# A decoder layer on one core: TensorE's routed blocks written out, key projection in fp16 triples, expert weights split in place, one difference for all mixes

## The chip, the cores and the metric

One core of a Trainium2 chip runs the whole layer. The metric is device time in microseconds (us), the median of several executions. Engines: TensorE (PE; its weight loads are PEld), VectorE (DVE), ScalarE (ACT), GpSimd (POOL) and SyncE (SP), which issues most DMAs. A cell of a trace is one instruction as the hardware profiler recorded it.

## What is computed

Input x is 16 sequences of 128 tokens of 256 channels (fp32); ctx has the same shape. Three parts follow each other, each on the layer-normalised result of the one before and added to it:

```
h   = layer_norm(x);  hh = h one token later
k,v,r = (h*m + hh*(1-m)) @ W.T          # m: tm_mk, tm_mv, tm_mr; W: Wk, Wv, Wr
x   = x + sigmoid(r) * wkv(k, v) @ Wo.T
h   = layer_norm(x);  hh = h one token later
kk  = (h*cm_mk + hh*(1-cm_mk)) @ Wkey.T                 # 1024 channels
x   = x + sigmoid((h*cm_mr + hh*(1-cm_mr)) @ Wcr.T) * (silu(kk) @ Wval.T)
...
x   = x + recurrence over tokens (keys: layernorm(x), values: ctx)
...
xt  = layernorm(x);  two of 8 experts a token, by sigmoid(xt @ w_router.T)
out = sum over the chosen experts of weight * (silu(xt@wg) * (xt@wu)) @ wd
out = out + two shared experts, on every token
```

## The kernel before, in words

Eight items of two sequences (256 tokens) run through steps t (the first mix and its projections), c (the second mix, key and value projections), d (the recurrence, router and row building) and e (the two shared experts). Then 39 routed blocks of 128 rows follow, each for one expert. Every engine has its list of steps written out by hand; the lists set the order, and semaphores join them. The four lists interleave the items, so that item 7 is in t while item 3 is in e.

A mix is made as two scaled evictions per 128 channels on ScalarE (`parts`, lines 505 to 511: `h*m` and `h*(1-m)`), which VectorE adds (`mix`, line 759). Before, `c_kk` multiplies fp32 by fp32 through `project` (line 1115). The shared and routed experts multiply a high and a low fp16 part of each number: three fp16 matmuls (high by high, high by low, low by high) for one product.

The expert weights arrive as fp32 in 40 pieces of 128x960, two shared experts first. ScalarE makes the high part (`p_hi`, line 664), VectorE the low one (`p_lo`, line 770). For the two shared experts both go to `Ws`; for the eight routed ones they go to a small buffer `pair`, from there to DRAM (`store_pair`), and later back into `W` (`load_weights`, `load_last_expert`), since `W` lies over the tiles of t, c and d.

A routed block b on TensorE is `gate_up(b)` (12 matmuls of 512 columns and six of 256) and `down(b-2)` (15 of 256); the expert number of a block is read into a register (`routed`), and picks the columns of `W`. TensorE loops over groups of six blocks; in a group's first block three numbers are read after the first six matmuls, in the next four one each. SP issues the transposed loads `m_x` and `m_hT`; GpSimd adds each block's result into the output in DRAM (`add_to_out`, line 482), and waits before each add for the landing of the one before. `keep_clock` puts matmuls of constants where TensorE waits (`WARM` says how many).

## Time and profile before

| | us |
|---|---|
| Median of 3 runs | 644.56 (643.38 to 644.92) |
| The profiled execution | 645.49 |
| Its span, from the first to the last instruction | 643.7 |
| Busy: PE, PEld, DVE, ACT, POOL | 590.7, 457.2, 421.7, 378.8, 180.2 |
| Moved by DMA | 110.93 MB |

Matmuls are pipelined, so a duration in a row is longer than the distance to the next start; where this text prices a matmul or a VectorE instruction, it takes the distance between starts in a run of them that has no gap. An fp32 matmul stands as two records. A piece in square brackets at a row's end is the idle time ahead of it and what ended it.

### The profile page before, as it was taken

Reading aid. Unit: us, or ns where it says so; the run is one execution under the profiler, and the core shown is the slowest. Engines: PE = TensorE matmul, PEld = TensorE weight load, DVE = VectorE, ACT = ScalarE, POOL = GpSimd, SP = SyncE. Lnnn points to the kernel's source line nnn. Section 1 sums busy time; section 2 is a strip of 40 time slices with the busy share of each in tenths; the row PEclk is TensorE's granted clock in tenths of the full one; section 3 lists DMA queues with packets and bytes.
Section 4 is the critical chain, followed back from the end, with each engine's and each line's share of the span. In section 5 each row is a group of like instructions: output and inputs, shape, how many; then the busy total and the mean of one; then the engine's idle time right before and its main releaser. Section 6 shows DMA issues by size and latency. Waiting matters only on the chain. (4 is left out here: it accounts for less than half of the span.)

```text
span 643.7 us, 12939 instructions
## 1 busy us (share of the span) xinstructions
PE 590.7 (92%) x3909; PEld 457.2 (71%) x3910; DVE 421.7 (66%) x821; ACT 378.8 (59%) x646; POOL 180.2 (28%) x257
## 2 busy tenths in 40 slices
PE   6799889999999999999989887997999999999992
PEld 2477668888888888888978675854666665666661
DVE  3553697888889788878898797642545444545440
ACT  4796989978688877885984655321323333333320
POOL 3212343221633116310252012301232223322232
PEclk8999999999999999999999998998999999999996
DMA  6999622461254424384559969639877777777862
GB/s 216 400 413 391 262 80 63 132 178 37 85 156 156 152 83 146 132 299 148 188 197 308 347 221 310 216 83 169 121 121 118 111 120 113 119 119 119 121 104 38
DMA packets 126017, 110.93 MB, mean 172 GB/s; under 512 B 95504, under 2 KB 108688, under 8 KB 125584
## 3 DMA queue, kind: packets, MB, share of 16 engines
q1 hardware_dynamic: 118816, 100.85, 54.7%
q0 software_dynamic: 7152, 9.44, 9.0%
q8 instruction: 29, 0.48, 0.3%
q14 instruction: 20, 0.16, 0.1%
HBM read 45.19 MB, written 45.09 MB: 140 GB/s over the span
## 5 line engine op out<-in xcount | busy, mean ns | idle before, releaser
L1223 PE MATMUL psum<-xs,Ws 128*128 128x256 f16 x960 | 114.4, 275 | 8.6 <-DMA xs<-xrow 6.9
L1223 PEld LDWEIGHTS psum<-xs,Ws 128*128 128x128 f16 x960 | 94.4, 99 | 23.1 <-issue 4.8
L482 POOL DMA_INDIRECT out<-m_y,m_to x39 | 60.6, 1555 | 167.7 <-DMA out<-m_y,m_to 126.8
L1257 PE MATMUL psum<-W,m_x 128*128 x234 | 80.7, 345 | 7.8 <-issue 7.4
L1258 PE MATMUL psum<-W,m_x 128*128 x234 | 80.6, 345 | 0.0
L1259 PE MATMUL psum<-W,m_x 128*128 x234 | 80.4, 344 | 0.0
L1025 DVE TENSOR_TENSOR m_h<-m_sg,psum 128x512 f32<-128x512 f32 x39 | 26.8, 688 | 60.6 <-PE psum L1259 58.5
L1115 PE MATMUL psum<-c_mk_,aw_c 128*128 128x256 f32 x256 | 60.5, 382 | 1.6 <-DVE g_h L993 0.8
L671 ACT ACTIVATE m_sg<-psum 128x512 f32<-128x512 f32 x39 | 23.3, 597 | 62.6 <-PE psum L1259 62.6
L1257 PE MATMUL psum<-W,m_hT 128*128 x195 | 54.3, 279 | 5.9 <-DMA m_hT<-m_parts 5.9
L1122 PE MATMUL psum<-aw_c,c_st_ 128*128 128x256 f32 x256 | 58.0, 380 | 0.7 <-ACT c_st_ L581 0.7
L1249 PE MATMUL psum<-Ws,g_hi 128*128 128x256 f16 x320 | 55.5, 276 | 1.0 <-DVE g_lo L1001 1.0
L472 POOL DMA_INDIRECT rows<-xrow,r_ix x32 | 37.9, 1184 | 60.9 <-DVE xrow L955 40.7
L1259 PE MATMUL psum<-W,m_hT 128*128 x195 | 54.5, 279 | 0.0
L1258 PE MATMUL psum<-W,m_hT 128*128 x195 | 54.4, 279 | 0.0
L1115 PEld LDWEIGHTS psum<-c_mk_,aw_c 128*128 128x128 f32 x256 | 47.0, 190 | 8.9 <-issue 3.3
L1122 PEld LDWEIGHTS psum<-aw_c,c_st_ 128*128 128x128 f32 x256 | 47.5, 190 | 7.4 <-ACT c_st_ L581 1.4
L673 ACT ACTIVATE m_sg<-psum 128x128 f32<-128x128 f32 x39 | 10.8, 278 | 59.8 <-PE psum L1259 59.8
L1257 PEld LDWEIGHTS psum<-W,m_x 128*128 128x128 f16 x234 | 22.9, 98 | 30.4 <-issue 12.0
L1249 PE MATMUL psum<-Ws,g_lo 128*128 128x256 f16 x160 | 44.2, 276 | 0.0
L645 ACT ACTIVATE g_sg<-psum 128x512 f32<-128x512 f32 x40 | 24.0, 601 | 28.0 <-PE psum L1223 22.5
L1037 DVE TENSOR_SCALAR m_y<-psum,m_sum 128x256 f32<-128x256 f32 x39 | 18.9, 484 | 31.9 <-PE psum L1259 31.9
(215 smaller groups left out, 1233.8 us busy)
## 6 DMA issues: line engine op xcount, KB each, us to landing
raw<-expert_w SPq DMA_DIRECT2D x40, 480.0 KB, 4.2
rows<-zeros SPq DMA_DIRECT2D x32, 544.0 KB, 11.2
pairs<-pair SPq DMA_DIRECT2D x32, 480.0 KB, 4.8
W<-pairs SPq DMA_DIRECT2D x7, 1920.0 KB, 11.0
xin<-x SPq DMA_DIRECT2D x8, 256.0 KB, 3.4
xres<-x SPq DMA_DIRECT2D x8, 256.0 KB, 3.4
ctxin<-ctx SPq DMA_DIRECT2D x8, 256.0 KB, 3.2
out<-x SPq DMA_DIRECT2D x8, 256.0 KB, 3.2
```

The costliest lines, as they stand in the source:

```text
L472: g.indirect_dma_start(out=row_steps, out_offset=bass.IndirectOffsetOnAxis(ap=R["ix"][q % 2][:, j, m:m + 1], axis=0), in_=sent[:, m, j * E ...
L482: g.indirect_dma_start(out=out, out_offset=bass.IndirectOffsetOnAxis(ap=M["to"][at6][:], axis=0), in_=M["y"][at6 % 3][:], in_offset=None, ...
L645: act_fn(G["sg"][u % 2][:], ring[BANK[f"e_g{p}"][i]], ACT.Silu).then_inc(S["e_silu"], 1)
L671: act_fn(M["sg"][:, 0:512], pG[k], ACT.Silu).then_inc(S["b_silu"], 1)
L1025: v.tensor_tensor(M["h"][:, 0:512], M["sg"][:, 0:512], pU[k], ALU.mult).then_inc(S["b_h"], 1)
L1115: last = pe.matmul(ps[:, m * TOK:(m + 1) * TOK], w[:, c, o * P:(o + 1) * P], src[:, c, :], start=(c == 0), stop=(c == HC - 1))
L1122: last = pe.matmul(ps[:, n * H:(n + 1) * H], src[:, c, n * P:(n + 1) * P], w[:, c, :], start=(c == 0), stop=(c == inputs - 1))
L1223: last = pe.matmul(ps[:, m * TOK:(m + 1) * TOK], Ws[:, s, part, at:at + P], x_part[c], start=(c == 0 and part == 0 and x_part is high), st ...
L1249: last = pe.matmul(pE[:, n * H:(n + 1) * H], h[u % 2][:, a], Ws[:, s, part, at:at + H], start=(p == 0 and m == 0 and n == 0 and h is G["hi ...
L1257: pe.matmul(ps, x_of(0, c), w_of(0, c), start=(c == 0), stop=False)
L1258: pe.matmul(ps, x_of(0, c), w_of(1, c), start=False, stop=False)
L1259: last = pe.matmul(ps, x_of(1, c), w_of(0, c), start=False, stop=(c == inputs - 1))
```

## The change

1. Key triples: `Wkey` holds a high and a low fp16 part in the place of the fp32 weights (`key_high`, `key_low`), the mixed input is split as well (`c_khigh` on ScalarE, `c_klow` on VectorE), and `c_kk` makes three fp16 matmuls for each fp32 one.
2. Mix: ScalarE evicts h once (`turned_h`); VectorE takes one difference of h and the token before (`step_of_h`) and makes each mix with one fused step per 128 channels.
3. Weights split in place: `p_hi` and `p_lo` write to `Ws` or straight to `W`. 28 pieces (two shared experts, five routed) are split in the shared stage. The last 12 are loaded into the room of `Ws` once the shared matmuls are done, and split between the routed blocks 0 to 11. Nothing is stored to DRAM and loaded back.
4. TensorE's 39 blocks are written out without a loop; each reads the number of the next. A block waits for the pieces of its own expert. The other engines write out the first 15 blocks.
5. New lists for all engines, with new tables of banks and clock-keeping matmuls (100 for 94).

```diff
-            def parts(now, late, src, name, ready):
...
-                    act_fn(now[:, c, :].rearrange("p (n t) -> p n t", n=NS), piece, ACT.Identity, bias=mixes[:, 2, m, c:c + 1], scale=mixes[:, 1, m, c:c + 1])
-                    last = act_fn(late[:, c, :, 1:T1], piece, ACT.Identity, bias=mixes[:, 4, m, c:c + 1], scale=mixes[:, 3, m, c:c + 1])
+            def turned_h(h, src, ln, ready):
+                for c in range(HC):
+                    last = act_fn(h[:, c, :, 1:T1], src[:, c * TOK:(c + 1) * TOK].rearrange("p (n t) -> p n t", n=NS), ACT.Identity,
+                                  bias=V[ln + "_b"][c], scale=V[ln + "_g"][c])
...
+            def step_of_h(d, h, ready):
+                v.tensor_tensor(d[:].rearrange("p c n t -> p (c n) t"), h[:, :, :, 1:T1].rearrange("p c n t -> p (c n) t"),
+                                h[:, :, :, 0:T].rearrange("p c n t -> p (c n) t"), ALU.subtract).then_inc(ready, 1)
+            def mix(dst, d, h, share, ready):
+                for c in range(HC):
+                    last = v.scalar_tensor_tensor(dst[:, c, :].rearrange("p (n t) -> p n t", n=NS), d[:, c], V[share][c], h[:, c, :, 0:T], ALU.mult, ALU.add)
...
+            def p_lo(n):
+                dve.wait_ge(S["p_hi"], n + 1)
+                v.tensor_tensor(split_of(n, 1), raw_of(n), split_of(n, 0), ALU.subtract).then_inc(S["p_lo"], 1)
...
+                    for m, o in enumerate((2 * j, 2 * j + 1)):
+                        for c in range(HC):
+                            for part, x_part in ((0, 0), (0, 1), (1, 0)):
+                                last = pe.matmul(ps[:, m * TOK:(m + 1) * TOK], Wkey[:, part, c, o * P:(o + 1) * P], C["kparts"][:, x_part, c],
...
+            for n in range(EARLY_PIECES, EARLY_PIECES + PIECES):
+                load_raw(n)
+            for b in range(AT_START):
                 load_x(b + 2, (b + 2) % UNROLL)
-                load_last_expert(b)
                 turn_h(b, b % 2)
+                if EARLY_PIECES + PIECES + b < ALL_PIECES:
+                    load_raw(EARLY_PIECES + PIECES + b)
...
+                e, w = expert
+                pe.wait_ge(S["p_lo"], e * PIECES + (E_S + 1) * PIECES)
...
-            with pe.Fori(late, GROUPS - 1) as group:
-                group_of_blocks(group)
+            for b in range(GROUPS_FROM, BLOCKS):
+                w |= dict(zip(entries_of(b), gate_up(b, b % 2, w[b], entries_of(b))))
+                down(b - 2, b % 2, w.pop(b - 2))
```

TensorE near the start, from the t projections of item 1 to the value projection of item 0 (`c_mk_`, `c_kparts`: key projection; `r_ones`: clock-keeping). Before:

```order
L1115 MATMUL psum<-t_mk_,aw_t 128x256 x4
L1115 MATMUL psum<-t_mv_,aw_t 128x256 x4
L1115 MATMUL psum<-t_mr_,aw_t 128x256 x4
L1109 MATMUL psum<-ident_sb,c_hnt 128x128 x4
L1104 MATMUL psum<-r_ones 128x512 x2
L1122 MATMUL psum<-aw_t,t_g 128x256 x4
L1115 MATMUL psum<-c_mk_,aw_c 128x256 x8
L1122 MATMUL psum<-aw_c,c_mr_ 128x256 x4
L1115 MATMUL psum<-c_mk_,aw_c 128x256 x8
L1122 MATMUL psum<-aw_c,c_st_ 128x256 x8
```

And now:

```order
L1107 MATMUL psum<-r_ones 128x512 x8
L1112 MATMUL psum<-ident_sb,c_hnt 128x128 x4
L1118 MATMUL psum<-t_mk_,aw_t 128x256 x4
L1118 MATMUL psum<-t_mv_,aw_t 128x256 x4
L1118 MATMUL psum<-t_mr_,aw_t 128x256 x4
L1125 MATMUL psum<-aw_c,c_mr_ 128x256 x4
L1166 MATMUL psum<-c_kparts,aw_c 128x256 x48
L1125 MATMUL psum<-aw_t,t_g 128x256 x4
L1125 MATMUL psum<-aw_c,c_st_ 128x256 x8
```

The 16 fp32 key matmuls became 48 in fp16, in one run, and the turn of item 0's c input moved ahead of item 1's t projections.

VectorE at the same place, from the first t mix of item 1 on (`t_mk_`, `t_mv_`, `t_mr_`: mixes; `Ws`: a weight piece). Before:

```order
L760 TENSOR_TENSOR t_mk_<-t_mk_,t_latek 128x512
L760 TENSOR_TENSOR t_mv_<-t_mv_,t_latev 128x512
L760 TENSOR_TENSOR t_mr_<-t_mr_,t_later 128x512
L788 TENSOR_TENSOR t_at<-t_et,psum 128x512
L793 TENSOR_TENSOR t_at<-t_at,t_ei 128x512
L799 SCALAR_TENSOR_TENSOR t_g<-t_th,t_at 128x512
L760 TENSOR_TENSOR c_mk_<-c_mk_,c_latek 128x512
```

And now:

```order
L736 TENSOR_TENSOR t_dt<-t_ht 128x512
L741 SCALAR_TENSOR_TENSOR t_mk_<-t_dt,vec,t_ht 128x256 x2
L746 TENSOR_TENSOR Ws<-raw,Ws 128x960
L741 SCALAR_TENSOR_TENSOR t_mv_<-t_dt,vec,t_ht 128x256 x2
L741 SCALAR_TENSOR_TENSOR t_mr_<-t_dt,vec,t_ht 128x256 x2
L736 TENSOR_TENSOR c_dt<-c_ht 128x512
L741 SCALAR_TENSOR_TENSOR c_mr_<-c_dt,vec,c_ht 128x256 x2
L741 SCALAR_TENSOR_TENSOR c_mk_<-c_dt,vec,c_ht 128x256 x2
L770 TENSOR_TENSOR t_at<-t_et,psum 128x512
L821 TENSOR_TENSOR c_kparts<-c_mk_,c_kparts 128x512
```

Three additions became a difference and six fused steps, and item 0's c mix with the low part of its key input now stands around item 1's `t_at`.

SP in one of the first routed blocks (`m_x`, `m_hT`: transposed loads; `W`, `Ws`: weight pieces). Before:

```order
L317 DMA_TRANSPOSE m_x<-rows 128x4x128
L318 ISA
L318 DMA m_ends<-rows 128x2x2
L308 DMA W<-pairs 128x2x1280
L325 DMA_TRANSPOSE m_hT<-m_parts 128x10x128
```

And now:

```order
L302 DMA_TRANSPOSE m_x<-rows 128x4x128
L303 ISA
L303 DMA m_ends<-rows 128x2x2
L310 DMA_TRANSPOSE m_hT<-m_parts 128x10x128
L289 DMA Ws<-expert_w 128x960
```

The weight piece moved behind the transpose; it comes in eight blocks instead of three, and four more pieces are issued ahead of the first of these.

## Rows read from the trace of the kernel before

**Rows 1.** Busy time by stretch: length, PE, PEld, DVE, ACT, POOL, clock, DMA share, GB/s.
```profile
120.00:320.00 200.00, 200.00 (x1410) 176.51 (x1409) 167.51 (x289) 161.04 (x275) 56.29 (x95) 1.00 0.44 141
345.40:398.40 53.00, 43.48 (x385) 36.72 (x383) 43.21 (x79) 31.42 (x46) 5.38 (x13) 0.99 0.95 285
398.40:423.70 25.30, 24.13 (x193) 19.95 (x193) 15.87 (x36) 7.45 (x12) 8.73 (x8) 0.89 0.57 206
423.70:442.00 18.30, 14.92 (x81) 8.30 (x82) 6.67 (x16) 4.82 (x9) 0.00 (x0) 0.91 0.70 138
442.00:643.70 201.70, 181.55 (x1216) 119.21 (x1214) 90.92 (x218) 58.01 (x108) 60.63 (x39) 0.97 0.73 113
```

**Rows 2.** Timeline of TensorE near 205 us: start, duration, engine, line, operation, count.
```profile
204.12 1.47 PE L1223 MATMUL psum<-xs,Ws 128*128 128x256 f16 x12
205.43 1.89 PE L1115 MATMUL psum<-c_mk_,aw_c 128*128 128x256 f32 x8
207.16 1.04 PE L1223 MATMUL psum<-xs,Ws 128*128 128x256 f16 x8
```

**Rows 3.** Item 7: c_z in VectorE's timeline, the transpose in the chain of waits.
```profile
345.43 0.68 DVE L827 SCALAR_TENSOR_TENSOR c_tc<-c_tc,psum 128x512 f32<-128x512 f32 x1
...
391.02 7.24 DMA xs<-xrow
```

**Rows 4.** DMA issues by line: count, median us to landing.
```profile
m_hT<-m_parts SPq DMA_TRANSPOSE x39, 3.4
...
xs<-xrow SPq DMA_TRANSPOSE x16, 3.1
```

**Rows 5.** Line 482, the adds to the output: what ended GpSimd's waits, and landing.
```profile
  DMA out<-m_y,m_to: 126.8, 36
...
DMA to landing us min/median/max: 3.6/4.3/6.0
```

**Rows 6.** Timeline of GpSimd: the first three adds and the last one.
```profile
442.01 1.61 POOL L482 DMA_INDIRECT out<-m_y,m_to  x1 [32.68 <-DVE m_y L1037]
448.80 1.59 POOL L482 DMA_INDIRECT out<-m_y,m_to  x1 [5.17 <-DVE m_y L1037]
455.70 1.55 POOL L482 DMA_INDIRECT out<-m_y,m_to  x1 [5.32 <-DMA out<-m_y,m_to]
...
636.08 1.55 POOL L482 DMA_INDIRECT out<-m_y,m_to  x1 [2.87 <-DMA out<-m_y,m_to]
```

**Rows 7.** Timeline of TensorE: first matmuls of two blocks, and the gap.
```profile
466.84 0.38 PE L1257 MATMUL psum<-W,m_x 128*128 x1
...
471.72 0.38 PE L1257 MATMUL psum<-W,m_x 128*128 x1
...
474.39 0.39 PE L1257 MATMUL psum<-W,m_x 128*128 x1 [1.21 <-issue]
```

**Rows 8.** Timeline of VectorE: additions of 512, fused steps of 256, weight pieces.
```profile
95.57 0.68 DVE L760 TENSOR_TENSOR t_mr_<-t_mr_,t_later 128x512 f32<-128x512 f32 x1
96.17 0.69 DVE L811 TENSOR_TENSOR c_xst<-xres,x 128x512 f32<-128x512 f32 x1
96.78 0.68 DVE L760 TENSOR_TENSOR c_mk_<-c_mk_,c_latek 128x512 f32<-128x512 f32 x1
...
107.03 0.48 DVE L851 SCALAR_TENSOR_TENSOR d_dlt<-d_ot,vec,d_kTt 128x256 f32<-128x256 f32 x1
107.42 0.48 DVE L852 SCALAR_TENSOR_TENSOR d_dlt<-d_kTt,vec,d_ot 128x256 f32<-128x256 f32 x1
...
109.55 1.13 DVE L770 TENSOR_TENSOR pair<-raw,pair 128x960 f16<-128x960 f32 x1
110.60 1.15 DVE L770 TENSOR_TENSOR Ws<-raw,Ws 128x960 f16<-128x960 f32 x1
```

**Rows 9.** Head of the routed stage: SP's first transpose of h, TensorE's wait, a weight piece.
```profile
430.70 1.36 SPq L325 DMA_TRANSPOSE m_hT<-m_parts  x1
...
437.78 0.28 PE L1257 MATMUL psum<-W,m_hT 128*128 x1 [2.71 <-DMA m_hT<-m_parts]
...
442.33 0.55 SPq L308 DMA_DIRECT2D W<-pairs  x1
```

More of the change, by code:

```diff
@@ L52 @@
 GROUPS = BLOCKS // UNROLL
[L53 to L63 removed]
+EARLY = E_S + 5
@@ L1075, in _ @@
+            e_h(3)(7); e_lo(2)(7); e_h(4)(7); e_lo(3)(7); e_lo(4)(7); e_base(7)
+            for b in range(AT_START):
                 gate(b, b % 2)
@@ L1277, in gate_up, with down @@
                 return read
-            def down(b, k, w):
+            def down(b, k, expert):
+                w = expert[1]
                 if not isinstance(b, int) or b > 1:
```

545 lines of the change are left out of this document (264 added, 281 removed).

## The prediction

> **What bounds the kernel now.** I read the busy time by stretch first, then the matmuls in order of time, then the end of the chain of waits, then the waits of GpSimd.
>
> The execution has two stages. The shared stage (eight items through the steps t, c, d and e) ends at 423.7 us, where TensorE's first routed matmul stands; the routed stage (39 blocks) takes the rest. From 120 to 320 us TensorE is busy 200.0 of 200 us, VectorE 167.5 and ScalarE 161.0 [rows 1]: the order of TensorE's work sets the pace there, with VectorE 84% full behind it. An fp32 matmul of 256 columns stands as two records; eight records take 207.16 - 205.43 = 1.73 us, 0.433 us a matmul, while twelve fp16 matmuls take 1.31 us, 0.109 each [rows 2].
>
> Then the last item is late. From its c_z at 345.4 us to its first shared matmul at 398.4 lie 53.0 us, in which TensorE is busy 43.5 [rows 1, 3]; the last link is the transpose of its rows, 7.24 us [rows 3] where the median is 3.1 [rows 4], with the DMA engines at 0.95 [rows 1]. After it the granted clock is 0.89 over 25.3 us [rows 1]: TensorE had waited, and part of the stretch runs at the lower level (1.2 of 2.4 GHz).
>
> In the routed stage TensorE looks like the bound, and the chain gives it most of the time, but the end is tied by something else as well. Each block's result is added to the output in DRAM by one DMA, and each add waits until the one before has landed: 36 of 39 waits of GpSimd there end on that landing, 126.8 us in all, and one add needs 3.6 to 6.0 us to land [rows 5]. From the third add (455.70) to the last (636.08) lie 180.4 us, 5.01 us an add [rows 6]. TensorE's block takes 471.72 - 466.84 = 4.88 us, plus a gap of 1.21 us once in six blocks, at the place where three expert numbers are read [rows 7], so 5.08 a block. Two chains of nearly equal pace: whoever shortens one meets the other.
>
> **The change part by part.** The sum is made against the profiled execution (645.49 us, of which the span is 643.7 and 1.8 lies around it); the median of the runs, 644.56, lies 0.9 below it.
>
> Key triples. 128 fp32 matmuls at 0.433 us (55.4) become 384 fp16 matmuls at 0.109 (41.9): -13.5 us of TensorE, all ahead of the last item's c_z. In the new order 72 more shared matmuls stand ahead of that point (984 for 912, +7.8 us) and 13 fewer clock-keeping ones of 512 columns (59 for 72, at twice 0.109: -2.8). Load ahead of c_z of item 7: -8.5 us. It counts in full while TensorE is the full engine.
>
> Against it stands VectorE. The new mix is one difference of 512 (0.61 us from start to start) and, for t, six fused steps of 256 at 0.39 [rows 8] for three additions of 0.61: 2.95 for 1.83, +1.1. For c it is one difference, four fused steps and the low part of the key input, 2.78 for 1.22, +1.6. That is +2.7 us an item, +22 in eight, and two pieces of the key weights (+2.3). Twelve of the 40 weight pieces at 1.05 us [rows 8] leave for the routed stage: -12.6. Net +11.5 us in the shared stage. Before item 7's c_z there are 20 pieces for 32, so the early items, where only 8 pieces stand, carry the growth. ScalarE loses ten evictions of 256 an item in t and six in c against one new copy of 512; that costs nothing, and it gives back order, since mix and keys no longer queue behind twelve evictions. I take -8.5 for the way to c_z; bounds -16 (the first items gain latency as well) and 0 (VectorE takes it all).
>
> Item 7 from c_z to its first shared matmul. Stores and reloads of the split weights (32 stores, ten loads) are gone, so the transpose should come down from 7.24 to about the median of 3.1 [rows 3, 4]: -4. VectorE splits five pieces there before and after, but has six fewer other instructions: -2. What is late next is VectorE's own run of scans, products and reciprocal. I take -6, bounds -9 and 0.
>
> The last item's shared work. The low clock may go if TensorE waits less; 25.3 us at 0.89 would be 22.5 at full clock [rows 1]. I take half, -1.5, bounds -3 and +1.
>
> The head of the routed stage, 423.7 to the first add at 442.0. The first transpose of h waits behind a 640 KB piece of weights, 430.70 to 437.78 [rows 9], against a median of 3.4 [rows 4]. SP now issues that transpose first, but four raw pieces precede it: -4, bounds -5.5 and -1.
>
> The blocks. Written out, TensorE's blocks should follow each other at 4.88 us: 39 read one number each, as four blocks of six do now without a gap. That takes TensorE below the adds (4.88 against 5.01), so the adds set the pace: 38 periods of 5.01 are 190.4 us, against 194.1 from 442.0 to 636.1 [rows 6], -3.7. But eight raw pieces of 480 KB now come in at one a block. The one period that shows an add beside such a piece (640 KB, issued at 442.33 [rows 9], followed by the add of 448.80) is 6.90 us [rows 6], 1.9 over the mean. So +0 to +1.9 each for eight adds; I take the middle, 0.9, +7.2, as the pieces are smaller and do not always coincide. Net +3.5, bounds -4 and +11. ScalarE's and VectorE's added piece (some 1.0 us each) lies in their idle time: from 442 us they are busy 58.0 and 90.9 of 201.7 [rows 1]; if that cover failed, 12 blocks would lose at most 1.0 us each, which the adds would hide in part.
>
> Here a rule speaks against the change. The Trainium skill (DMA: Bandwidth & Descriptors, section on latency and other measured facts) says that the fixed part of a DMA is mostly the trip to HBM, which is 0.2 us on average and 2 us under high load. By it each add beside a raw piece would be 1.8 us longer, 14.4 us for eight instead of my 7.2, and the sum 7 us higher, which is still inside the forecast's own range. The trace agrees in direction: landings run from 3.6 to 6.0 us [rows 5].
>
> After the last add nothing changes (7.6 us).
>
> Sum: -8.5 - 6 - 1.5 - 4 + 3.5 = -16.5 us. 645.5 - 16.5 = 629.0 for an execution like the profiled one, 628 on the scale of the median.
>
> **Rivals.**
> 1. The adds are no bound, they only follow TensorE. For: the first two adds shown wait for VectorE's result, not for a landing [rows 6]. Against: 36 of 39 waits end on the landing. Then the blocks gain the five gaps of 1.2 us [rows 7], 6 in all, and pay no contention: -8.5 - 6 - 1.5 - 4 - 6 = -26, 619 us.
> 2. VectorE takes the gain of stage one. For: 84% busy before, and early items have +2.7 us each. Against: the pieces leave those items. Then the first term is 0 and the second keeps only the transpose: 0 - 4 - 1 - 4 + 3.5 = -5.5, 639 us.
> 3. The other side: VectorE sets the pace of the whole shared stage. The difference, the fused steps and the low part lie on the path of each item from turned rows to t and c matmuls, and all 11.5 us of added work appear: +11.5 - 4 + 1 - 4 + 3.5 = +8, 652 us. It decides where VectorE passes about 92% of a stretch in which TensorE now shows gaps. Against: 0.84 is its share now, and the pieces leave the same items.
> 4. The change does not shorten the blocks: each block pays for its register read what the head pays now (1.21 us). Then blocks of 6.1 us, 38 of them 231 us, pass the adds by 33 us: 662 us. It begins to count at 0.13 us a block and eats the whole forecast at 0.65. Against: single reads show no gap now.
>
> **How the numbers follow.** Forecast (618 to 637 us) 0.56; rival 1 (and all below 618) 0.12; rival 2, 0.16; rival 3, 0.08; rival 4, 0.03; 0.05 for no difference, where small parts cancel. A measurement of this kernel tells 0.3% (1.9 us) from no change. Faster: 0.56 + 0.12 + 0.16 = 0.84; same 0.05; slower 0.11. The likeliest case's own range is 618 to 637; adding the terms' bounds, and most of rivals 1 and 2, gives 612 to 643 for 8 in 10.
>
> **What would show it.** Right: key matmuls at 0.109 us and no gap on TensorE between 120 and 300 us; item 7's transpose near 3 us; routed blocks at 4.88 us without the 1.2 us gap; first add 14 to 15 us after the first routed matmul; adds 5.0 us apart (6 in the first eight), each waiting for the one before, and GpSimd falling further behind TensorE block by block, with TensorE done 15 us or more before the end. Wrong: gaps on TensorE in the shared stage that end on VectorE's mix or low part (rivals 2 and 3); blocks over 5 us with the adds waiting for VectorE's result (rival 4); adds that speed up with TensorE (rival 1).

## The result and the profile after

| | before | after |
|---|---|---|
| Median, 20 executions each (us) | 644.67 (642.18 to 648.67) | 643.55 (636.44 to 652.17) |
| The profiled execution | 645.49 | 645.34 |
| Its span | 643.7 | 643.6 |

The ratio after to before is 0.9949, with an interval of 0.9924 to 0.9974: some 3.3 us faster. It is taken over the executions in the chip's fast state (two of after's, 650.68 and 652.17 us, are slow ones), so it is not the ratio of the medians. The forecast was 628 (612 to 643): a gain of the right sign, a fifth of the size, and half a microsecond outside the range. Cut at the marks of the prediction's sum, the two profiled executions stand so (the pair shows none of the 3.3 us; executions of after spread over 16 us):

| Stretch (us) | before | after | forecast | found |
|---|---|---|---|---|
| (i) start to item 7's c_z | 345.4 | 346.4 | -8.5 | +1.0 |
| (ii, iii) c_z to the first routed matmul | 78.3 | 70.1 | -7.5 | -8.2 |
| (iv) to the first add | 18.3 | 17.75 | -4 | -0.55 |
| (v) first add to the last | 194.07 | 201.64 | +3.5 | +7.6 |
| after the last add | 7.62 | 7.67 | 0 | 0 |

The mark c_z is the VectorE step that multiplies an item's gate with its value projection, near the end of its step c. The marks come from timelines (start, duration, engine, line, operation, count, and in brackets the idle time ahead and what ended it). VectorE, after, at c_z of item 7, which answers to [rows 3]:

```profile
346.44 0.69 DVE L826 SCALAR_TENSOR_TENSOR c_tc<-c_tc,psum 128x512 f32<-128x512 f32 x1 [1.76 <-PE psum L1125]
```

TensorE, after, at the first routed matmul:

```profile
416.54 0.39 PE L1276 MATMUL psum<-W,m_x 128*128 x1 [1.69 <-issue]
```

GpSimd, after: the first two adds and the last, beside [rows 6]:

```profile
434.29 2.48 POOL L463 DMA_INDIRECT out<-m_y,m_to  x1 [29.41 <-DVE m_y L1036]
441.88 1.59 POOL L463 DMA_INDIRECT out<-m_y,m_to  x1 [5.11 <-DMA out<-m_y,m_to]
...
635.93 1.55 POOL L463 DMA_INDIRECT out<-m_y,m_to  x1 [3.04 <-DMA out<-m_y,m_to]
```

TensorE reaches the routed blocks 7 us earlier and GpSimd the first add 7.7 us earlier, and yet the last add comes at the same time. The adds' own line, after, beside [rows 5]:

```profile
  DMA out<-m_y,m_to: 105.2, 29
  DVE m_y L1036: 50.5, 7
...
DMA to landing us min/median/max: 3.5/4.2/6.7
```

Of 39 adds 29 wait for a landing, of the same length as before.

Busy time by stretch, after (columns as in [rows 1]: length, PE, PEld, DVE, ACT, POOL, granted clock, DMA share, GB/s):

```profile
60.00:120.00 60.00, 49.70 (x269) 39.59 (x266) 49.93 (x93) 42.10 (x66) 25.00 (x42) 0.89 0.32 108
120.00:320.00 200.00, 196.20 (x1507) 172.75 (x1508) 176.17 (x315) 136.24 (x213) 56.44 (x91) 1.00 0.22 64
345.40:398.40 53.00, 48.89 (x424) 40.70 (x423) 46.25 (x85) 32.93 (x46) 9.99 (x14) 1.00 0.24 77
398.40:416.40 18.00, 13.83 (x100) 9.70 (x98) 9.03 (x19) 3.60 (x6) 4.95 (x6) 0.91 0.25 75
442.00:643.60 201.60, 176.49 (x1171) 113.86 (x1169) 96.17 (x219) 62.74 (x112) 59.41 (x38) 0.96 0.79 118
```

And before, the early stretch, which the prediction had not asked for:

```profile
60.00:120.00 60.00, 54.10 (x282) 43.09 (x282) 47.72 (x85) 55.81 (x95) 23.92 (x40) 1.00 0.44 158
```

From 120 to 320 us TensorE is nearly as full as before. From 60 to 120 us it is 4.4 us less busy and its clock is 0.89, where before it was 1.00. That is where the first term was lost: from c_z of item 0 to c_z of item 1 lie 30.5 us before and 41.1 after. From c_z of item 1 to that of item 7 lie 255.9 before and 250.0 after, a gain of 5.9; and c_z of item 0 comes 3.6 us earlier. (Seven kernels, after, a_two, a_sp, a_two_sp, a_nolate, a_spread and a_y6, have the same code up to there: in their profiles c_z of item 0 lies between 55.4 and 58.7 us and that of item 7 between 344.8 and 349.1, so such a figure is good to some 2 us.) The same columns from the start to item 7's c_z, before and after:

```profile
0.00:345.43 345.43, 326.65 (x2041) 273.02 (x2043) 265.10 (x475) 277.14 (x472) 105.43 (x197) 1.00 0.55 189
0.00:346.44 346.44, 322.44 (x2222) 271.14 (x2223) 284.55 (x527) 226.14 (x352) 105.64 (x201) 0.98 0.37 130
```

TensorE is busy 4.2 us less, where the sum had 8.5, and idle 24.0 us for 18.8, for which the sum had nothing.

TensorE, after, in that place:

```profile
74.56 1.12 PE L1112 MATMUL psum<-ident_sb,t_hnt 128*128 128x128 f32 x4 [3.99 <-ACT t_hnt L507]
76.01 7.80 PE L1166 MATMUL psum<-c_kparts,aw_c 128*128 128x256 f16 x48 [0.34 <-DVE c_kparts L821]
```

TensorE waits 4.0 us for ScalarE's normalised rows, and the 48 key matmuls behind them take 7.80 us. At 0.109 each they would take 5.2. The first half of them runs at 0.213, the lower of the two clock levels (1.2 of 2.4 GHz): the granted clock is 0.51 from 76.01 to 81.10 us and 1.00 behind it.

### The profile page after: what moved, and what is told of

Its sections match the earlier page's. It is cut to its first block, busy times and chain, and to the rows that moved or that the text cites. A ratio compares the mean times of both kernels' runs of the same rounds, so it can differ in the third digit from the quotient of the medians.

```text
span 643.6 us, 12950 instructions
## 1 busy us (share of the span) xinstructions
PE 583.9 (91%) x4043; PEld 448.6 (70%) x4043; DVE 450.1 (70%) x875; ACT 336.0 (52%) x532; POOL 181.8 (28%) x257
## 4 chain that ended last, share of the span: by engine, by line
DMA 28%; PE 11%; DVE 8%; issue 7%; ACT 2%; POOL 1%; POOLq 1%; SPq 0%; DVEq 0%; ACTq 0%
DMA out<-m_y,m_to 27%; PE psum L1125 3%; PE psum L1268 2%; PE psum L1238 2%; PE psum L1166 2%; DMA raw<-expert_w 1%; DVE d_ndt L883 1%; DVE W L746 1%; DVE g_lo L1000 1%; DVE g_h L992 1%; ACT W L653 1%; PE psum L1107 1%; PE psum L1276 1%; PE psum L1278 1%; PE psum L1277 1%
## 5 line engine op out<-in xcount | busy, mean ns | idle before, releaser
L1238 PE MATMUL psum<-xs,Ws 128*128 128x256 f16 x960 | 113.0, 274 | 1.2 <-DVE g_h L992 0.9
L463 POOL DMA_INDIRECT out<-m_y,m_to x39 | 62.0, 1590 | 170.6 <-DMA out<-m_y,m_to 105.2
L453 POOL DMA_INDIRECT rows<-xrow,r_ix x32 | 35.9, 1122 | 75.3 <-DVE xrow L954 43.2
L1166 PE MATMUL psum<-c_kparts,aw_c 128*128 128x256 f16 x384 | 45.9, 281 | 1.0 <-DVE t_at L770 0.7
L1166 PEld LDWEIGHTS psum<-c_kparts,aw_c 128*128 128x128 f16 x384 | 38.4, 101 | 8.1 <-DVE t_at L770 1.0
```

The lines of the kernel that those rows point to most:

```text
L453: g.indirect_dma_start(out=row_steps, out_offset=bass.IndirectOffsetOnAxis(ap=R["ix"][q % 2][:, j, m:m + 1], axis=0), in_=sent[:, m, j * E ...
L463: g.indirect_dma_start(out=out, out_offset=bass.IndirectOffsetOnAxis(ap=M["to"][at6][:], axis=0), in_=M["y"][at6 % 3][:], in_offset=None, ...
L1166: last = pe.matmul(ps[:, m * TOK:(m + 1) * TOK], Wkey[:, part, c, o * P:(o + 1) * P], C["kparts"][:, x_part, c], start=(c == 0 and part == ...
L1238: last = pe.matmul(ps[:, m * TOK:(m + 1) * TOK], Ws[:, s, part, at:at + P], x_part[c], start=(c == 0 and part == 0 and x_part is high), st ...
```

## The experiments

All ratios are against the kernel before, with 95% intervals. c0-c1 is the time from c_z of item 0 to that of item 1. Head is the time from the first routed matmul to the first add, and adds that from the first add to the last; all three come from the one profiled execution of each kernel.

| Kernel | Ratio | Median | c0-c1 | Head | Adds |
|---|---|---|---|---|---|
| before | 1 | 644.67 | 30.5 | 18.3 | 194.1 |
| after | 0.9949 (0.9924 to 0.9974) | 643.55 | 41.1 | 17.8 | 201.6 |
| a_fp32 | 1.0104 (1.0045 to 1.0163) | 651.96 | 40.8 | 15.5 | 203.6 |
| a_relief | 0.9875 (0.9836 to 0.9915) | 638.37 | 40.9 | 16.4 | 200.5 |
| a_mix | 0.9943 (0.9905 to 0.9982) | 643.32 | 41.3 | 18.2 | 202.1 |
| a_order | 1.0075 (1.0015 to 1.0136) | 650.32 | 47.2 | 15.4 | 197.0 |
| a_keys | 0.997 (0.9938 to 1.0002) | 642.08 | 43.0 | 15.2 | 199.2 |
| a_warm | 0.996 (0.9933 to 0.9988) | 643.54 | 42.9 | 15.4 | 199.3 |
| a_two | 0.9892 (0.9853 to 0.9931) | 638.41 | 40.7 | 15.9 | 197.5 |
| b_two | 1.000 (0.997 to 1.0029) | 645.44 | 30.5 | 16.6 | 197.3 |
| a_sp | 0.9928 (0.9873 to 0.9982) | 641.45 | 40.7 | 18.4 | 197.1 |
| a_two_sp | 0.9787 (0.9741 to 0.9833) | 631.39 | 42.4 | 18.1 | 186.6 |
| b_two_sp | 0.9954 (0.9928 to 0.998) | 642.67 | 30.5 | 17.5 | 194.6 |
| a_nolate | 0.9884 (0.9851 to 0.9918) | 639.49 | 40.6 | 14.4 | 200.3 |
| a_spread | 1.0004 (0.998 to 1.0028) | 645.58 | 40.6 | 14.3 | 207.8 |
| a_sp_warm | 0.9894 (0.9841 to 0.9947) | 641.30 | 40.6 | 17.9 | 195.5 |
| a_all | 1.0451 (1.0405 to 1.0497) | 675.01 | 41.4 | 14.4 | 239.5 |
| a_y6 | 0.9966 (0.9935 to 0.9997) | 643.80 | 40.7 | 15.3 | 203.0 |
| a_all_y6 | 0.9967 (0.9935 to 1.0) | 644.94 | 44.2 | 14.8 | 206.0 |
| a_ks_y6 | 0.9911 (0.9878 to 0.9944) | 639.23 | 41.3 | 18.6 | 195.7 |

One caution first. In seven of these kernels (after, a_fp32 to a_warm) the routed stage is the same code, and from the first routed matmul to the last add they took 212.4 to 220.3 us in their profiles, 216.7 on average. So a difference of some 4 us there between two single profiles tells nothing, and small effects need the timed ratios.

### The shared stage: keys, VectorE, order

**a_fp32: the keys in fp32 again, all else as after.**

```diff
-        Wkey = aw_c[:, HC * H:HC * H + HC * FF].bitcast(F16).rearrange("p (a c n) -> p a c n", a=2, c=HC)
+        Wkey = weight_of(aw_c, HC * FF, HC * H, HC)
...
-            p_hi(2); c_hn(0); p_hi(3); c_h(0); t_q(1); t_e(1); c_khigh(0); t_tanh(1); c_tanh(0); c_silu(0)(0); c_silu(1)(0)
+            p_hi(2); c_hn(0); p_hi(3); c_h(0); t_q(1); t_e(1); t_tanh(1); c_tanh(0); c_silu(0)(0); c_silu(1)(0)
```

> The changed kernel with the key product put back to fp32 matmuls (no splitting of the key weights and of the key input); everything else as changed. Theory T, TensorE is the full engine on the way to the last item's c_z: 128 matmuls at 0.433 us for 384 at 0.116, +10.8 us of TensorE, so c_z of item 7 comes 7 to 11 us later than 346.3 and the end 6 to 10 us later. Rival, the chain of the items through VectorE, GpSimd and ScalarE sets c_z: less than 3 us later, and the early gaps of TensorE are filled by the longer matmuls.

VectorE, a_fp32, at c_z of item 7:

```profile
356.89 0.69 DVE L821 SCALAR_TENSOR_TENSOR c_tc<-c_tc,psum 128x512 f32<-128x512 f32 x1 [1.77 <-PE psum L1120]
```

10.4 us later than in after, and the whole is 1.55% of 645, 10 us, slower. So the key triples alone are worth 10.4 us where 13.5 stood. And with the fp32 keys c0-c1 is still 40.8, while c_z of item 1 to that of item 7 takes 256.7, as before (255.9). So the new order without the triples costs 11.5 us, of which 10.3 fall between c_z of items 0 and 1: that interval is the place of the loss.

Not all of it is waiting. In TensorE's list before, item 3's t projections stand behind item 1's value projection (`c_kv0(1); c_kv1(1); t_k(3)`); in the new one they stand ahead of its end (`t_k(3); t_r(3); c_kv0(1); t_v(3); d_yT(0); c_kv1(1)`), and so inside this interval. The interval in before and in a_fp32 (the first figure behind the length is TensorE's busy time):

```profile
59.01:89.52 30.51, 27.86 (x129) 21.57 (x128) 24.29 (x38) 28.80 (x52) 12.53 (x16) 1.00 0.62 239
59.45:100.22 40.77, 33.37 (x153) 27.06 (x152) 34.10 (x61) 24.95 (x38) 16.01 (x27) 0.96 0.39 143
```

TensorE is busy 5.5 us longer and idle 4.75 us longer. The busy part is mostly that moved work. It is gone from behind the interval, but the order puts more shared matmuls there (the +5.0 of the sum), so that stretch is no shorter than before. The idle part, and the lower clock behind it, are what the sum left out.

**a_relief and a_mix: less work on VectorE.** a_relief copies the high part for the low part of an early piece (0.41 us for 1.15, 28 times), so the products lack the low part; a_mix makes one mix for t and one for c and uses it in the place of the others.

```diff
-                v.tensor_tensor(split_of(n, 1), raw_of(n), split_of(n, 0), ALU.subtract).then_inc(S["p_lo"], 1)
+                if n < EARLY_PIECES:
+                    v.tensor_copy(split_of(n, 1), split_of(n, 0)).then_inc(S["p_lo"], 1)
```

> The changed kernel with VectorE relieved in the shared stage: the low part of the 28 early weight pieces is a plain fp16 copy of the high part instead of a subtraction (the routed and shared products are off by the low part). Theory B, VectorE took the gain of the key triples: the gaps of TensorE between 60 and 120 us shrink by half or more, c_z of the last item comes 5 to 9 us earlier than 346.3, the first routed matmul as much earlier than 416.4, and the end follows by 5 to 9 us. Rival B', the order of the in-order queues (ScalarE's and GpSimd's part of the normalisations) holds the first items: c_z of the last item and the end move by less than 2 us.

```diff
-            t_stats(0); decay_rows(); p_lo(0); p_lo(1); t_d(0); t_mix("k")(0); t_mix("v")(0); t_mix("r")(0); key_low()
+            t_stats(0); decay_rows(); p_lo(0); p_lo(1); t_d(0); t_mix("k")(0); key_low()
```

> The changed kernel with VectorE relieved of about as much mixing as the change added: t computes one of its three mixes and uses it for all three products, c one of its two (v and r of t are off), some 2.6 us less an item. Theory B, VectorE's added mixing costs the first items: the time from c_z of item 0 to that of item 1 falls from 41.0 us to 36 to 38, TensorE's gaps of 2.4 and 4.4 us at 66 and 70 us halve, c_z of item 7 comes 4 to 7 us earlier and the end follows. Rival, the gaps come from the place of item 3's turn in TensorE's order, ahead of item 1's keys: the interval stays above 40 us and c_z of item 7 moves by less than 2 us.

What TensorE waited for from 60 to 85 us (total us, times, longest), a_relief:

```profile
PE psum L1115 <- ACT t_hnt L507: 3.5, 1, 3.5
```

And a_mix:

```profile
PE psum L1117 <- ACT t_hnt L511: 4.2, 1, 4.2
```

With VectorE relieved the wait is still there and still ends on ScalarE, and c0-c1 does not move (40.9 and 41.3). VectorE's load is not what holds this place. a_relief does gain as a whole, but behind c_z of item 7 (which comes at 345.4): from there to the first routed matmul it takes 66.1 us instead of 70.1 (68.4 to 70.1 in the seven kernels named above), where VectorE splits its last early pieces.

**a_order, a_keys, a_warm: the place itself, moved.** a_order puts ScalarE's normalised rows (`t_hn(3)`) ahead of two pieces and the statistics for them earlier on VectorE. a_keys lets TensorE do the key matmuls before it turns those rows. To get there it also splits their input earlier on ScalarE and VectorE and uses another PSUM bank. a_warm is to keep TensorE's clock with 18 more constant matmuls in the wait.

```diff
-            d_hn(0); d_kT(0); c_tanh(1); d_relu2(0); d_relu1(0); d_exp1(0); p_hi(5); p_hi(6); d_exp2(0); t_xn(3); t_hn(3)
+            d_hn(0); d_kT(0); c_tanh(1); d_relu2(0); d_relu1(0); d_exp1(0); t_xn(3); t_hn(3); p_hi(5); p_hi(6); d_exp2(0)
```

> The changed kernel with three steps of item 3 put ahead in their queues: its row statistics ahead of item 0's scan on VectorE, its two normalisations ahead of two weight pieces and an exponential on ScalarE. Theory B', the order in these queues holds the first items: TensorE's gap of 4.4 us at 70 us falls under 2, c_z of items 1 and 2 come 2 to 4 us earlier, c_z of item 7 and the end 1 to 3 us earlier. Rival: the gap turns up again in the next step, and c_z of item 7 moves by less than 1 us.

```diff
-            d_turn(0); c_cr(1); t_o(2); t_turn(3); c_kk(0)(1); c_kk(1)(1); c_kk(2)(1); c_kk(3)(1); t_k(3); t_r(3); c_kv0(1)
+            d_turn(0); c_cr(1); t_o(2); c_kk(0)(1); c_kk(1)(1); c_kk(2)(1); c_kk(3)(1); t_turn(3); t_k(3); t_r(3); c_kv0(1)
```

> The changed kernel, whole, with item 1's key matmuls put ahead of item 3's turn in TensorE's order (their input is split ahead of item 0's exponentials and scan on ScalarE and VectorE, one PSUM bank is another, 8 clock-keeping matmuls stand ahead of the keys for 6 ahead of the turn). Theory O, the place of item 3's turn costs the first items: TensorE no longer waits 4.4 us at 70 us, the 24 key matmuls there run at 0.109 instead of 0.213, c_z of items 1 to 7 and the first routed matmul come 3 to 5 us earlier than in the changed kernel (c_z of item 1 at most 38 us after that of item 0, instead of 40.6 to 41.3), and the end 2 to 4 us. Rival, a wait of the same length turns up in the next step: the interval stays above 40 us.

```diff
-WARM = dict(t_turn={0: 25, 1: 2, 3: 6}, t_k={0: 7}, t_o={0: 6}, c_turn={0: 8}, d_turn={0: 5}, d_yT={7: 6}, e_down1={6: 9}, e_u3={7: 6}, down={0: 8, 1: 6, 2: 6})
+WARM = dict(t_turn={0: 25, 1: 2, 3: 24}, t_k={0: 7}, t_o={0: 6}, c_turn={0: 8}, d_turn={0: 5}, d_yT={7: 6}, e_down1={6: 9}, e_u3={7: 6}, down={0: 8, 1: 6, 2: 6})
```

> The changed kernel with 24 clock-keeping matmuls for 6 ahead of item 3's turn, where TensorE waits 4.4 us and then runs 24 key matmuls at 0.213 us instead of 0.109. Theory K, the lower clock after that gap is part of what the first items lose: the key matmuls there run at 0.109, c_z of item 1 and of item 7 come 2 to 3 us earlier, the end too. Rival: the added matmuls only delay the turn, or the next wait takes what they give: c_z of item 7 within 1 us.

TensorE's waits from 60 to 85 us in a_order:

```profile
PE psum L1107 <- DVE x L787: 5.5, 1, 5.5
```

TensorE's timeline in a_keys:

```profile
70.97 5.41 PE L1166 MATMUL psum<-c_kparts,aw_c 128*128 128x256 f16 x48 [1.53 <-DVE c_kparts L821]
76.93 0.63 PE L1112 MATMUL psum<-ident_sb,t_hnt 128*128 128x128 f32 x4 [0.55 <-ACT t_hnt L507]
84.46 3.54 PE L1118 MATMUL psum<-t_mk_,aw_t 128*128 128x256 f32 x8 [6.90 <-ACT c_st_ L565]
```

All three missed. In a_order the wait turned up earlier and on VectorE (5.5 us), and c0-c1 grew to 47.2. In a_keys the key matmuls do run at full clock (5.41 us) and the wait for the rows is 0.55, but the next matmuls wait 6.9 us for a PSUM bank that ScalarE's silu frees: the rival of that run. In a_warm the key matmuls still took 7.07 us. None of the kernels with the new order brought c0-c1 below 40.6; all of them have the moved t projections in it. What is shown is that it is neither the fp32 or fp16 form of the keys nor VectorE's load. Which position in the new lists costs the idle time stays open: moving one of them only moved the wait, to VectorE in a_order and to ScalarE's silu in a_keys. The chain of waits of a_fp32 passes this place:

```profile
67.95 1.16 DVE d_ot L838
...
71.60 0.68 DVE t_st L724 x2
...
74.92 0.80 POOL t_rr L421
75.72 0.95 ACT d_ext L595
76.67 0.99 ACT t_xnt L492 x2
...
78.64 1.12 PE psum L1107 x4
```

So the wait that ends on ScalarE's rows goes back through GpSimd's part of the normalisation to item 3's statistics on VectorE (`t_st`), which stand in its list behind item 0's scan (`d_ot`). As far as this chain shows, the wait hangs on the order in three engines' lists.

### The routed stage: three chains of nearly equal pace

The prediction knew two chains, the adds and TensorE. The third is SyncE, which issues three loads in each block. Its waits in after from 450 to 620 us (the issuing queue's own view; total, times, longest):

```profile
SPq L239 <- DVE m_parts L1030: 1.0, 1, 1.0
```

In 170 us SyncE waits once. It is full with issuing, at 5.16 us a block (from m_x to m_x, mean of 29). The Trainium skill (Perfetto Trace Analysis, section "What "DMA-bound" means") names the issuing engine's sequencer, beside the DMA engines, as one of the things on which a DMA-bound kernel is bound, and gives a track solid with DMA slices as its sign. The trace agrees in part: the queue has 1.0 us of waits in 170 at a DMA share of 0.79, but its track is not solid (in the rows of a_two below the three issues of a block fill some 3.3 of 5.1 us).

Before shows the same in the same 170 us, at 5.09 us a block:

```profile
SPq L229 <- PE psum L1259: 0.7, 3, 0.3
```

So the third chain could be read ahead of the change. Five kernels take the chains apart, in after and in before.

**a_two, b_two: two chains of adds.** Odd blocks' adds go to a second buffer that nobody reads (the output lacks them), so each add waits only for the last but one.

```diff
-                    wait_apart(pool, (S["acc_out"], b * 16))
-                g.indirect_dma_start(out=out, out_offset=bass.IndirectOffsetOnAxis(ap=M["to"][at6][:], axis=0),
-                                     in_=M["y"][at6 % 3][:], in_offset=None, compute_op=ALU.add).then_inc(S["acc_out"], 16)
+                    wait_apart(pool, (S["acc_out"][k], (b - k) * 8))
+                g.indirect_dma_start(out=(out, out2)[k], out_offset=bass.IndirectOffsetOnAxis(ap=M["to"][at6][:], axis=0),
+                                     in_=M["y"][at6 % 3][:], in_offset=None, compute_op=ALU.add).then_inc(S["acc_out"][k], 16)
```

> The changed kernel; the adds of odd blocks go to a second buffer in DRAM that nobody reads, so each add waits only for the add two blocks earlier (the output lacks the odd blocks). Theory A, the chain of adds binds the whole routed stage after the change: the adds follow VectorE's results by about 0.8 us from first to last, TensorE runs its blocks at 4.88 us without the small gaps, the last add starts at about 434.2 + 38 x 4.88 + 3 = 623 us instead of 635.8, and the kernel is 11 to 14 us faster than the changed kernel as it stands. Rival, the adds only follow: the last add moves by less than 2 us. Second rival, two adds in flight slow each other on one queue: landings of 6 to 8 us instead of 4.2, and half of the gain or less.

> The same edit on the kernel before. Theory A': before the change the two chains were nearly equal, the adds at 5.11 us a block and TensorE at 5.08 with its gaps, so freeing the adds brings little: 1.5 to 4 us, and the adds then follow VectorE's results by 0.8 us instead of 2 to 3. Rival, the adds bound the kernel before as hard as after: 8 us or more. Rival, the adds bound nothing before: no change within 1 us.

GpSimd's waits at the adds in a_two, 434 to 640 us:

```profile
POOL out L466 <- DVE m_y L1039: 100.8, 29, 5.0
```

Now the adds wait for VectorE, as they should when nothing holds them. Yet they come 5.20 us apart, and the kernel gains 3.7 us on after where 11 to 14 stood in the expectation; in before (b_two) there is nothing. The chain of waits of a_two says who took over (the page's shares of the span by engine):

```profile
PE 19%; SPq 15%; DVE 8%; issue 8%; DMA 4%; ACT 4%; POOL 1%; POOLq 0%; DVEq 0%; ACTq 0%
```

In after that line reads:

```profile
DMA 28%; PE 11%; DVE 8%; issue 7%; ACT 2%; POOL 1%; POOLq 1%; SPq 0%; DVEq 0%; ACTq 0%
```

The 28% of DMA, nearly all of it the adds' landings, have given way to 15% on SyncE's queue, which had none. SyncE in a_two, its timeline of two blocks and a half:

```profile
500.27 1.85 SPq L311 DMA_TRANSPOSE m_hT<-m_parts  x1
503.52 1.21 SPq L303 DMA_TRANSPOSE m_x<-rows  x1
504.93 0.42 SPq L304 DMA_DIRECT2D m_ends<-rows  x1
505.62 1.64 SPq L311 DMA_TRANSPOSE m_hT<-m_parts  x1
508.61 1.22 SPq L303 DMA_TRANSPOSE m_x<-rows  x1
510.02 0.43 SPq L304 DMA_DIRECT2D m_ends<-rows  x1
510.66 2.35 SPq L311 DMA_TRANSPOSE m_hT<-m_parts  x1
```

From 450 to 620 us it waits 5.1 us in two places, none of them here. Between the rows stand the program's register reads, branches and semaphores, which do not count as busy.

**a_sp, a_two_sp, b_two_sp: SyncE relieved.** The load of `m_ends`, and the wait before it, go to ScalarE's queue; the other two kernels do this beside the two chains of adds.

```diff
-                if not isinstance(b, int) or b >= UNROLL:
-                    wait_apart(sp, (S["b_sum"], b - UNROLL + 1))
...
-                sp.dma_start(M["ends"][at6][:], row_ends[bass.ds(at * P, P)]).then_inc(S["b_ends"][at6], 16)
...
+            def load_ends(b, at6):
+                if not isinstance(b, int) or b >= UNROLL:
+                    wait_apart(act, (S["b_sum"], b - UNROLL + 1))
+                at = act.value_load(block_rows[0:1, bass.ds(b, 1)], min_val=0, max_val=E_R * TILES - 1)
+                act.dma_start(M["ends"][at6][:], row_ends[bass.ds(at * P, P)]).then_inc(S["b_ends"][at6], 16)
```

> The changed kernel with one of the three DMA issues of each routed block, the small load of row ends, moved from SyncE to ScalarE with a register read of its own (SyncE has shown no wait in the routed stage and 5.1 to 5.3 us of issuing a block). Theory S, SyncE, the adds and TensorE are three chains of nearly one pace: SyncE falls to about 4.6 us a block, but the adds still wait for each other at about 5.1 us, so the end moves by no more than 4 us. Rival S', SyncE alone sets the pace and the adds only follow it: blocks of 4.9 us and an end 7 to 10 us earlier.

> Both edits together, on the changed kernel: the adds of odd blocks in a second buffer that nobody reads (the output lacks them), and the load of row ends issued by ScalarE. Theory S: with both chains out of the way TensorE sets the pace at 4.88 to 4.98 us a block; from first to last add 186 to 190 us where the two chains alone took 197.5, and the kernel 7 to 11 us faster than with the second buffer alone (638.4). Rival, TensorE's own register reads cost 0.2 us or more a block once they are written out: 5.1 us a block or more, and no more than 3 us won.

> The kernel before with both relieving edits: the adds of odd blocks in a second buffer that nobody reads (the output lacks them), and the load of row ends issued by ScalarE. Theory S with the looped blocks: TensorE is then the bound, at 4.85 us a block and a gap of 1.0 to 1.7 us in each six, 5.05 to 5.1 in the mean, and the kernel gains no more than 3 us where the changed kernel gained 12 by the same edits. Rival, writing the blocks out is worth nothing: the looped blocks run at 4.85 too, and the kernel gains 7 us or more.

GpSimd's waits in a_sp:

```profile
POOL out L460 <- DMA out<-m_y,m_to: 132.5, 37, 6.1
```

With SyncE alone relieved, 37 of 39 adds wait for a landing: the adds are the bound, at 4.92 us apart after the first eight, and the gain on after (1.4 us by the ratios) can't be told from none. With both relieved, a_two_sp, GpSimd's waits:

```profile
POOL out L463 <- DVE m_y L1054: 126.8, 32, 29.7
```

And SyncE's, 450 to 620 us:

```profile
SPq L240 <- DVE m_parts L1048: 23.1, 26, 3.4
```

Both wait for VectorE now, which waits for TensorE; the chain of waits is 35% PE, and after the first eight the adds come 4.84 us apart, the 4.88 of TensorE's block that the prediction had worked out. From the first add to the last it is 201.6 in after, 197.5 and 197.1 with one chain relieved, 186.6 with both. The two in the middle lie within the 197.0 to 203.6 of the seven kernels with one routed code, the last 10 us below all of them. In the timed ratios one relieved chain gives 3.7 or 1.4 us on after, both give 10.4. That is the mark of two chains that stand side by side.

In before the second buffer alone gives 197.3 and both edits 194.6, for 194.1, and no more than 0.5% in time. What holds b_two_sp shows in TensorE's waits, 442 to 612 us:

```profile
PE psum L1277 <- issue: 7.3, 6, 1.4
```

These are the gaps of [rows 7], one in six blocks. In a_two_sp the same view has:

```profile
PE psum L1294 <- DMA m_hT<-m_parts: 0.7, 2, 0.4
PE psum L1294 <- issue: 0.2, 1, 0.2
```

So writing the blocks out does remove the gaps, as the prediction had it, and is worth about 8 us in these two profiles (194.6 to 186.6), but only to a kernel in which neither the adds nor SyncE hold TensorE.

### The head and the late pieces

**a_nolate, a_spread.** a_nolate leaves the 12 late pieces out. a_spread loads all of them, but one a block from block 0 on, none ahead of the first transpose of h, and splits each two blocks later.

```diff
-            for n in range(EARLY_PIECES, EARLY_PIECES + PIECES):
-                load_raw(n)
...
-                if EARLY_PIECES + PIECES + b < ALL_PIECES:
-                    load_raw(EARLY_PIECES + PIECES + b)
+                if EARLY_PIECES + b < ALL_PIECES:
+                    load_raw(EARLY_PIECES + b)
```

(a_spread; a_nolate has the lines with a minus alone, leaves out the splits as well, and uses the fifth expert's weights in the blocks of the last three.)

> The changed kernel without the twelve late weight pieces: they are neither loaded nor split, and the blocks of the last three experts use the weights of the fifth (the output is off there). Theory C, the raw pieces lengthen the adds beside them: the first eight links fall from a mean of 5.95 us to about 5.1, the first transposes of h come down too, and the end comes 7 to 11 us earlier. Rival, the links are long because transposes and adds crowd the queue whatever is loaded: the first eight links stay above 5.6 us and the end moves by less than 3 us.

> The changed kernel, whole, with the twelve late weight pieces loaded one after each of the first twelve transposes of h, instead of four ahead of the first and eight after it (split two blocks later). Theory H, the four pieces hold the first transposes: from the first routed matmul to the first add 14.5 to 16 us instead of 17.8, one add more lies beside a piece (+0.9), and the end comes 1 to 3 us earlier. Rival: the head is set by TensorE and the first eight adds only get longer; no change within 1 us, or slower.

Without pieces ahead of the first transpose the head is 14.4 and 14.3 us, the 14 to 15 that the prediction gave. With them it is 15.2 to 18.6 in the kernels that leave this place as after has it. So the four pieces cost some 1 to 4 us. In a_nolate the adds of the first eight blocks come 5.21 us apart, for 5.95 in after: 0.74 a piece, 6 us in all. But behind them it runs at 5.29, since the adds wait for VectorE (81.6 us, 21 times) and SyncE sets the pace (0.4 us of waits from 450 to 620). In a_spread the head's gain is paid back in the adds: 6.43 us apart in the first eight, 207.8 in all. A piece costs the adds what it no longer costs the head.

### The edits together, and a loop

**a_sp_warm, a_all, a_y6, a_all_y6, a_ks_y6.** a_sp_warm is a_sp with a_warm. a_all is a_keys with a_spread and a_sp. The last three give each block's result six buffers instead of three: after, a_all, and a_keys with a_sp.

```diff
-        M = dict(h=kept("m_h", [P, INNER]), y=[kept(f"m_y{k}", [P, H]) for k in range(3)])
+        M = dict(h=kept("m_h", [P, INNER]), y=[kept(f"m_y{k}", [P, H]) for k in range(UNROLL)])
...
-                    dve.wait_ge(S["acc_out"], (b - 2) * 16)
+                    dve.wait_ge(S["acc_out"], (b - UNROLL + 1) * 16)
```

> The whole computation, on the changed kernel: the load of row ends issued by ScalarE and the 24 clock-keeping matmuls ahead of item 3's turn. By theories S and K together 2 us of SyncE and 2 to 3 us of clock: 638 to 640 us, below both kernels. If the adds take back what comes earlier, 641 to 643.

> The whole computation with three correct edits together on the changed kernel: item 1's keys ahead of item 3's turn, the late pieces spread, and the load of row ends issued by ScalarE. By theories O, H and S 3, 2 and 2 us: 634 to 638 us, below both kernels by more than the measurement is uncertain. If the chain of adds takes it back, 640 to 643.

> The changed kernel, whole, with six buffers for the scaled result of a block instead of three, so that VectorE waits for an add only when it is six blocks behind. Theory L, three buffers let a chain of adds that falls behind hold VectorE, and through it SyncE's transposes, which then start just after each add and lengthen it: in the profile of the changed kernel VectorE waits for adds only 4.7 us, so the median gains 0 to 3 us, and the executions of 650 us and more go. Rival, the buffers are of no account: median and spread stay as they are.

> The three edits together that gave 675 us, with six buffers for the scaled result instead of three. Theory L: VectorE no longer waits 93.5 us for adds, landings go from 5.2 back to 4.2 us, links from 6.0 to 5.0, and the kernel takes 634 to 642 us. Rival, the longer links come from the later weight pieces or the row ends on ScalarE's queue: 665 us or more.

> The whole computation on the changed kernel: item 1's keys ahead of item 3's turn, the load of row ends issued by ScalarE, six buffers for the scaled result; the late pieces as changed. By theories S and L 636 to 640 us with no execution over 650, below both kernels. If the adds are the bound whatever stands before them, 640 to 643.

a_all was a surprise: 675.01 us, and all six executions between 671 and 681. Its adds come 6.0 us apart to the end. What VectorE waited for, 440 to 660 us:

```profile
DVE m_y L1049 <- DMA out<-m_y,m_to: 93.5, 30, 4.9
```

In a_all_y6:

```profile
DVE m_y L1049 <- DMA out<-m_y,m_to: 2.0, 3, 1.0
```

The timelines of a_all, SyncE and then GpSimd:

```profile
521.56 1.36 SPq L307 DMA_TRANSPOSE m_hT<-m_parts  x1
...
527.47 1.35 SPq L307 DMA_TRANSPOSE m_hT<-m_parts  x1
```

```profile
520.95 1.88 POOL L458 DMA_INDIRECT out<-m_y,m_to  x1 [4.02 <-DVE m_y L1049]
526.86 1.88 POOL L458 DMA_INDIRECT out<-m_y,m_to  x1 [4.03 <-DMA out<-m_y,m_to]
```

In each block the transpose of h is issued 0.6 us after the add, and the add then lands after 5.2 us (median), where it takes 4.2 in after and 4.2 in a_ks_y6. With three result buffers VectorE waits for that landing, TensorE and SyncE wait for VectorE, and so the next transpose is issued at the same distance from the next add: the disturbance repeats itself. With six buffers VectorE no longer waits, the adds come 5.0 us apart, and a_all_y6 takes 644.94, 30 us less than a_all (634 to 642 had been expected). That the buffers close the loop is shown by this pair. What starts it is not: a_keys, a_spread and a_sp, each alone, don't fall into it in their profiles. Single executions of a_relief, a_sp and a_sp_warm took 674.43, 676.67 and 667.86 us and are left out of the ratios; there is no trace of them, and whether they are the same loop is open.

In after itself six buffers change nothing (a_y6, 643.80). The best versions that leave nothing out are a_sp_warm (0.9894) and a_ks_y6 (0.9911, 639.23 us): about 1% faster than before. Their intervals overlap that of after, so a gain over it, of 0.4 to 0.55%, is likely but not shown.

Two edits were not tried. Adds that wait only where the expert changes would need waits that depend on data. And the transposes of h on ScalarE's queue would put transposes of two queues in flight together, against which the Trainium skill warns (DMA: Bandwidth & Descriptors, section "Silent corruption: two transposing streams in flight at once"). No run here shows that.

## Why the prediction was wrong, step by step

**(i) The way to item 7's c_z: the failed step.** Forecast -8.5, found +1.0, most of the miss and outside the term's own bounds (-16 and 0). The triples gave 10.4 of 13.5. The rest of the order, counted at +5.0 (more shared matmuls, fewer clock-keeping ones), cost 11.5. The sentence that fell is "It counts in full while TensorE is the full engine". Up to item 7's c_z TensorE's busy time fell by 4.2 us, not 8.5 (the 48 keys at the lower clock alone take 2.6 of the rest), and its idle time, put at nothing, grew by 5.2 us, 5.1 of them between c_z of items 0 and 1. TensorE is full from 120 us on, and behind c_z of item 1 the gain came (5.9 us). I had read [rows 1] from 120 to 320 us and extended it to the first 120, where the items have not yet filled the pipeline, the order decides which wait ends last, and a wait of 4.0 us was followed by 24 matmuls at half the clock. Which entry of the lists makes the wait is open. ScalarE's lost evictions "cost nothing", I wrote. Its load did fall (55.8 to 42.1 us from 60 to 120), but the wait of 4.0 us there ends on when its rows come, not on how much it has to do.

**(ii, iii) Item 7's late part: right.** Forecast -7.5, found -8.2. The transpose of its rows lands in 2.5 us, for 7.24 [rows 3]. The clock behind it did not recover (0.91 in the 18.0 us before the routed stage), but the stretch is shorter.

**(iv) The head: right in kind, smaller in size.** Forecast -4, bounds -5.5 and -1, found -0.55 in this profile, -2.1 on average of the seven kernels with the same routed code (16.3 us). "Four raw pieces precede it" was in the text, and the two runs without them show that they were the rest: 14.4 and 14.3.

**(v) The adds: right in kind, with a chain missed.** Forecast +3.5, bounds -4 and +11, found +7.6; on average of the seven kernels +6.4. The first eight came 5.95 us apart (5.01 + 0.9 had been said), the other thirty 5.14 and not 5.01, which is 3.8 us. By the 2 us of HBM trip under load that the Trainium skill gives (DMA: Bandwidth & Descriptors, section "Latency and other measured facts"), eight adds beside a piece would have cost 14.4 us more, by the prediction's estimate; the trace does not agree, it has (5.95 - 5.14) x 8 = 6.5, near the 7.2 from rows. What was overlooked is SyncE, though before's trace has it (0.7 us of waits in 170). The blocks were to follow at 4.88, but after's m_x loads are issued at 5.16, and a TensorE that waits for its input can't be faster. TensorE's gaps in blocks are smaller but not gone (3.8 us in seven from 442 to 612). That the adds bound the stage was right as far as the waits say, and relieving them alone (a_two) gave 3.7 us; that is what tells one bound from two.

**The rivals.** Rival 1 (adds that follow TensorE) did not come: 29 of 39 wait for a landing. Rival 2's number, 639, is the nearest of the four and lies within after's executions, but its cause is refuted by a_relief and a_mix: it was not VectorE's load. Rival 3 falls with it. Rival 4 asked for blocks over 5 us that the adds wait for; the blocks are over 5 us, but for SyncE's pace and not for a register read, and the adds wait for landings. (Its two thresholds do not follow: against the 197.6 us that the text itself gives the adds, it would begin to count at 0.32 us a block, not 0.13, and eat the forecast at 0.75, not 0.65.) Nearest of all came the case given 0.05, no difference because parts cancel: in the profiled pair -8.2 and +7.6 do, though the timed runs differ by 3.3 us.

**The signs.** Seen: key matmuls at 0.109 where the clock is full; item 7's transpose near 3; adds 6 apart in the first eight and about 5 behind; GpSimd falling behind (an add starts 0.8 us after its block's result at first, some 8 us from the 16th block on); TensorE's last matmul 17 us before the end. Missed: no gap from 120 us on (3.8 us of 200), the first add 14 to 15 us behind the first routed matmul, and blocks at 4.88.

## What to carry to other kernels

A full engine in the steady stretch does not make a saved microsecond count in the start-up, so read the first items by themselves, wait by wait, before a term is extended to them. Before a stage is called bound by one chain, look at every queue that runs once a block, also at those that are never "busy": one that hardly waits may be a bound of its own, however little its engine computes. It need not be the only one: SyncE waited as little in before, and there relieving it together with the adds gave 3 us. Where two such chains stand side by side, relieve both in one experiment; one at a time showed 3.7 and 1.4 us here, both together 10.4.

## What the runs showed that I had not expected

- SyncE's issue of the transpose of h takes 1.28 to 1.38 us in 36 of 39 blocks before, and up to 2.35 in a_two (at 510.66 us). Most of the long ones begin 1.4 to 2.6 us after an add's issue (most of the short ones of before 3.6 to 5.6 us after); why was not tested. From block 9 on its mean is 1.36 before and 1.56 after.
- An add's landing goes with its phase to that transpose: 5.2 us (median) in a_all, where the transpose is issued 0.6 us after it in block after block, 4.2 in after, a_all_y6 and a_ks_y6. With three result buffers the phase holds itself, and 645 us become 675.
- After a wait of 4.0 us, 24 of 48 matmuls ran at 0.213 instead of 0.109 us; 18 more constant matmuls in that wait did not prevent it (7.07 for 7.80 us).
